# Two bias adds of a graph network on another engine, and the head of the kernel in another order

## The edit

The ten adds of b2 move from GpSimd to VectorE, behind the ten masks that it makes in the stage before. The GCN stage counts two of its signals on one semaphore instead of two. In the head, half of Wk is loaded behind six of the ten row blocks and the row-shaped edge indices behind it, the other half later; the row keys are made in the middle of the norm; four units of K are placed between the turns, with the units of K ordered by row chunk; ScalarE calls Sqrt once ahead of the norm; ScalarE stores only four turned blocks within the norm and six behind it; the sums over equal edges begin two units later (seven units ahead of the first); the cutting of the edge weights moves behind the first comparison of keys.

```diff
--- before.py
+++ after.py
@@ -167,7 +167,7 @@
         norm_steps = [sem(f"norm_{n}") for n in ("stats", "mean_var", "root", "inverse", "turned", "normed", "turned_stored")]
         norms = [0]
 
-        def norm_and_turn(name, xin, hout, arrive, produce=None, ahead=3, turn_banks=(4, 4)):
+        def norm_and_turn(name, xin, hout, arrive, produce=None, ahead=3, turn_banks=(4, 4), held=NB):
 
@@ -219,13 +219,13 @@
                     nc.scalar.activation(sd[0:B, i:i + 1], mv[0:B, i, 1:2], ACT.Sqrt, bias=epst[0:B, :]).then_inc(root, 1)
                     if i >= 1:
                         norm(i - 1)
-                    if i >= ahead + 1:
+                    if ahead + 1 <= i <= ahead + held:
                         store(i - ahead - 1)
                 norm(NB - 1)
-                for i in range(NB - ahead - 1, NB):
+                for i in range(min(NB - ahead - 1, held), NB):
                     store(i)
 
-            def tensor(pe, follow=None, beside=None):
+            def tensor(pe, follow=None, beside=None, order=None):
                 def turn(i):
                     pe.wait_ge(done, past + i + 1)
                     if i >= banks:
@@ -234,6 +234,9 @@
                         last = nc.tensor.transpose(ps[:, bank0 + i % banks, k * B:(k + 1) * B],
                                                    hout[:, i, k * 128:(k + 1) * 128], ident[0:B, 0:B])
                     last.then_inc(turned, 1)
+                if order:
+                    order(turn)
+                    return
                 for i in range(NB + ahead + 2):
                     if i < NB and produce:
                         produce(pe, i)
@@ -249,7 +252,7 @@
 
 
         s_x = [sem(f"x{j}_loaded") for j in range(NB // 2)]
-        s_edges = sem("edges_loaded")
+        s_edges, s_edgerows, s_wk2 = sem("edges_loaded"), sem("edge_rows_loaded"), sem("wk_second_half_loaded")
         s_attr = sem("attr_loaded")
         s_w = [sem(f"w{j}_loaded") for j in range(3)]
         s_par = sem("parameters_loaded")
@@ -298,11 +301,11 @@
         FILL_DMAS = 12
         zeros = view(Mem.zeros, FILL)
 
-        def load_x(queue, dest, part):
+        def load_x(queue, dest, part, pairs=range(NB // 2)):
 
 
             a, b = ((0, 112), (112, B))[part]
-            for j in range(NB // 2):
+            for j in pairs:
                 pair = x[2 * j * B:(2 * j + 2) * B, :].rearrange("(a p) d -> p a d", p=B)
                 queue.dma_start(dest[a:b, 2 * j:2 * j + 2, :], pair[a:b]).then_inc(s_x[j], 16)
 
@@ -310,23 +313,27 @@
             if i % 2 == 0:
                 dve.wait_ge(s_x[i // 2], 32 * times)
 
-        ln0_v, ln0_s, ln0_pe, _, h0_turned = norm_and_turn("ln0", h0, h0, x_block_loaded, ahead=1)
+        ln0_v, ln0_s, ln0_pe, _, h0_turned = norm_and_turn("ln0", h0, h0, x_block_loaded, ahead=1, held=4)
         def ln0_sync(sp):
-            load_x(sp, h0, 0)
+            wk_rows, wk_tile = wk0.rearrange("(k p) n -> p k n", p=128), w[1]
+            load_x(sp, h0, 0, range(3))
+            sp.dma_start(wk_tile[:, :, 0:D // 2], wk_rows[:, :, 0:D // 2]).then_inc(s_w[1], 16)
+            sp.dma_start(e_rowkey[:, 0, :].bitcast(I32), srcrow).then_inc(s_edgerows, 16)
+            sp.dma_start(e_rowkey[:, 1, :].bitcast(I32), dstrow).then_inc(s_edgerows, 16)
+            load_x(sp, h0, 0, range(3, 5))
             sp.dma_start(e_int[:, 0, :], src).then_inc(s_edges, 16)
             sp.dma_start(e_int[:, 1, :], dst).then_inc(s_edges, 16)
-            sp.dma_start(e_rowkey[:, 0, :].bitcast(I32), srcrow).then_inc(s_edges, 16)
-            sp.dma_start(e_rowkey[:, 1, :].bitcast(I32), dstrow).then_inc(s_edges, 16)
+            sp.dma_start(wk_tile[:, :, D // 2:D], wk_rows[:, :, D // 2:D]).then_inc(s_wk2, 16)
             sp.dma_start(e_bounds.rearrange("p a b -> p (a b)"), bounds.to_broadcast([B, 2 * TILES])).then_inc(s_edges, 16)
             for a, b in ((0, 112), (112, B)):
                 sp.dma_start(e_exp[a:b].rearrange("p a b -> p (a b)"), attr[a:b]).then_inc(s_attr, 16)
-            for j, a in ((1, wk0), (0, wq0), (2, wv0)):
+            for j, a in ((0, wq0), (2, wv0)):
                 sp.dma_start(w[j], a.rearrange("(k p) n -> p k n", p=128)).then_inc(s_w[j], 16)
             for a, b in ((bn0s, bn0), (par2s, par2), (par3s, par3)):
                 sp.dma_start(a.rearrange("p a b -> p (a b)"), b).then_inc(s_par, 16)
             sp.dma_start(b1s, b1).then_inc(s_par, 16)
 
-            sp.wait_ge(s_key, 7)
+            sp.wait_ge(s_key, 3)
             sp.dma_start(keys.rearrange("(t b) -> t b", t=TILES // 2), e_rowkey[:, 0, :]).then_inc(s_keysave, 16)
 
         def ln0_gpsimd(pool):
@@ -350,19 +357,24 @@
         def ln0_vector(dve):
             nc.vector.memset(zeros, 0.0).then_inc(s_zero, 1)
             dve.wait_ge(s_const, 10)
-            ln0_v(dve)
-            dve.wait_ge(s_edges, 80)
+            def row_keys(dve, j):
+                if j == 2:
+                    dve.wait_ge(s_edgerows, 32)
+                    for a in range(2):
+                        nc.vector.tensor_copy(e_rowkey[:, 2 + a, :], e_rowkey[:, a, :].bitcast(I32)).then_inc(s_key, 1)
+                if j == 3:
+                    dve.wait_ge(s_key, 2)
+                    nc.vector.scalar_tensor_tensor(out=e_rowkey[:, 0, :], in0=e_rowkey[:, 2, :], scalar=float(N),
+                                                   in1=e_rowkey[:, 3, :], op0=ALU.mult, op1=ALU.add).then_inc(s_key, 1)
+
+            ln0_v(dve, row_keys)
+            dve.wait_ge(s_edges, 48)
             nc.vector.tensor_copy(e_srcf, e_int[:, 0, :]).then_inc(s_key, 1)
             nc.vector.tensor_copy(e_dst, e_int[:, 1, :]).then_inc(s_key, 1)
-            dve.wait_ge(s_key, 2)
+            dve.wait_ge(s_key, 5)
             nc.vector.scalar_tensor_tensor(out=e_key, in0=e_srcf, scalar=float(N), in1=e_dst,
                                            op0=ALU.mult, op1=ALU.add).then_inc(s_key, 1)
             nc.vector.tensor_copy(e_tmp[:, 0:1], e_dummy.bitcast(I32)).then_inc(s_key, 1)
-            for j in range(2):
-                nc.vector.tensor_copy(e_rowkey[:, 2 + j, :], e_rowkey[:, j, :].bitcast(I32)).then_inc(s_key, 1)
-            dve.wait_ge(s_key, 6)
-            nc.vector.scalar_tensor_tensor(out=e_rowkey[:, 0, :], in0=e_rowkey[:, 2, :], scalar=float(N),
-                                           in1=e_rowkey[:, 3, :], op0=ALU.mult, op1=ALU.add).then_inc(s_key, 1)
             nc.vector.tensor_scalar(e_lo, e_srcf, float(FOLD), None, ALU.is_ge).then_inc(s_fold, 1)
             nc.vector.tensor_scalar(e_digit, e_srcf, 2.0 * FOLD, 65280.0, ALU.is_ge, ALU.mult).then_inc(s_fold, 1)
             dve.wait_ge(s_fold, 2)
@@ -376,12 +388,28 @@
                                            op0=ALU.mult, op1=ALU.add).then_inc(s_fold, 1)
 
         def ln0_tensor(pe):
+            def first_keys(turn):
+                for i in range(4):
+                    turn(i)
+                pe.wait_ge(s_w[1], 16)
+                pe.wait_ge(h0_turned[0], h0_turned[1] - NB + 4)
+                qkv0[0](pe, only=0)
+                for i in range(4, 7):
+                    turn(i)
+                qkv0[0](pe, only=1)
+                for i in range(7, NB):
+                    turn(i)
+                pe.wait_ge(s_wk2, 16)
+                qkv0[0](pe, only=2)
+                qkv0[0](pe, only=3)
+
             pe.wait_ge(s_const, 10)
-            ln0_pe(pe)
+            ln0_pe(pe, order=first_keys)
 
         def ln0_scalar(act):
             load_x(act, h0, 1)
             act.wait_ge(s_const, 10)
+            nc.scalar.activation(sd[:, NB - 1:NB], epst[:, :], ACT.Sqrt)
             ln0_s(act)
             act.wait_ge(s_attr, 32)
             nc.scalar.activation(e_exp, e_exp, ACT.Exp).then_inc(s_exp, 1)
@@ -430,10 +458,10 @@
 
         MC = [(m, c0, cn) for m in range(KT) for c0, cn in CHUNKS]
 
-        def turned_units(*terms):
+        def turned_units(*terms, order=None):
 
             return [[(wt[:, k, m * 128:(m + 1) * 128], inp[:, k, c0:c0 + cn]) for wt, inp in terms for k in range(KT)]
-                    for m, c0, cn in MC]
+                    for m, c0, cn in order or MC]
 
         def natural_units(*terms):
             return [[(inp[:, k, i * B:(i + 1) * B], wt[:, k, :]) for wt, inp in terms for k in range(KT)]
@@ -533,14 +561,16 @@
                 return go
             return pe_, run("a"), run("d"), done, ready
 
+        CM = [(m, c0, cn) for c0, cn in CHUNKS for m in range(KT)]
+
         def store_qk0(e, u, bank):
-            m, c0, cn = MC[u % 12]
+            m, c0, cn = CM[u] if u < 12 else MC[u - 12]
             return copy_by(e, (kT if u < 12 else aT)[:, m, c0:c0 + cn], bank[:, 0:cn])
 
         def store_qkv0(e, u, bank):
             return store_qk0(e, u, bank) if u < 24 else copy_by(e, vn[:, u - 24, :], bank)
 
-        qkv0 = products("qkv0", turned_units((w[1], hT)) + turned_units((w[0], hT)) + natural_units((w[2], hT)),
```

(52 more changed lines are left out.)

## The computation

```python
h = jnp.maximum(_layernorm(x, axis=-1), 0.0)      # block 0
K = (h @ Wk)                                      # then Q = h @ Wq, V = h @ Wv
...
h = jnp.maximum(_layernorm(x, axis=-1), 0.0)      # block 1
z = relu(mean(h) @ Wl1.T + h @ Wr1.T + b1)
x = x + mean(z) @ Wl2.T + z @ Wr2.T + b2          # b2: the bias that is added to x early
...
p = jnp.exp(logits + att_bias)                    # block 3: exp(edge_attr_8), summed over equal (src, dst)
```

## Where the time went without the edit

| what | us |
|---|---|
| median of the runs | 1361.08 |
| the profiled execution, its own time | 1358.38 |
| its span | 1356.6 |
| PE / DVE / ACT / POOL busy | 1259.3 / 838.6 / 626.6 / 553.5 |
| first product of K on PE (after 3.40 idle, ended by the load of Wk) | 25.89 |
| row keys made on VectorE until | 21.94 |
| last scatter on POOL begins; the ten adds of b2 | 702.84; 704.79 to 717.05 |
| PE idle in front of the third row block of `x2` | 22.37 |

### Profiler output for the unedited kernel

How to read it: one execution, slowest core, us unless ns; L and a number is a source line. 1 busy time by engine, 2 the same in 40 slices (tenths; PEclk the granted TensorE clock), 3 DMA queues, 4 the chain that set the end, 5 groups by cost and what they waited for, 6 DMA issues and landing times. The chain is left out here.

```text
span 1356.6 us, 19393 instructions
## 1 busy us (share of the span) xinstructions
PE 1259.3 (93%) x7776; PEld 724.0 (53%) x7776; DVE 838.6 (62%) x1374; ACT 626.6 (46%) x997; POOL 553.5 (41%) x246
## 2 busy tenths in 40 slices
PE   5999989999999699999957999969999999999998
PEld 3566763333333445555523444544556777777775
DVE  6897976899999691205002226363118888888885
ACT  5115878999998410010001111142016666666664
POOL 0000000588888788587881000003004444444443
PEclk9999999999999699999988999969999999999999
DMA  7579999411111411313110003071108777777750
GB/s 207 194 214 343 343 339 335 114 3 3 3 3 4 103 3 4 88 10 65 4 4 0 0 0 109 1 158 34 42 13 201 173 176 170 174 194 175 173 133 24
DMA packets 103928, 147.08 MB, mean 108 GB/s; under 512 B 72985, under 2 KB 73615, under 8 KB 101297
## 3 DMA queue, kind: packets, MB, share of 16 engines
q1 hardware_dynamic: 32911, 144.35, 37.8%
q0 software_dynamic: 70720, 1.06, 5.2%
q10 hardware_dynamic: 195, 0.27, 0.1%
HBM read 86.24 MB, written 59.05 MB: 107 GB/s over the span
## 5 line engine op out<-in xcount | busy, mean ns | idle before, releaser
L677 POOL DMA_INDIRECT edge_weights<-mem x170 | 375.8, 2210 | 325.7 <-issue 291.0
L415 PE MATMUL ps<-mem 128*128 128x417 f32 (+2 forms) x816 | 316.0, 543 | 4.5 <-DMA mem<-in_wk 3.4
L1632 POOL TENSOR_TENSOR mem<-mem 125x1250 f32<-125x1250 f32 x40 | 150.6, 3765 | 242.0 <-ACT mem L1724 242.0
L415 PEld LDWEIGHTS ps<-mem 128*128 128x128 f32 (+1 forms) x816 | 153.5, 191 | 143.2 <-issue 139.3
L492 PE MATMUL ps<-mem 125*128 125x417 bf16 (+1 forms) x1040 | 194.1, 348 | 4.0 <-DVE mem L1379 1.6
L1724 ACT ACTIVATE mem<-mem 125x1250 f32<-125x1250 f32 x80 | 108.3, 1353 | 113.2 <-DVE mem L1768 113.1
L492 PEld LDWEIGHTS ps<-mem 125*128 125x128 bf16 x1040 | 100.6, 97 | 97.7 <-issue 3.5
L1768 DVE CUSTOM_DVE_ANT_0 mem<-ps,mem 125x1251 f32<-125x1251 f32 x80 | 113.7, 1459 | 42.8 <-PE ps L1644 28.8
L1129 DVE SCALAR_TENSOR_TENSOR mem<-mem 125x834 f32<-125x834 f32 (+1 forms) x120 | 118.8, 1015 | 19.5 <-ACT mem L1040 18.7
L1048 ACT ACTIVATE mem<-ps,mem 125x834 f32<-125x834 f32 (+1 forms) x120 | 108.7, 964 | 9.9 <-PE ps L934 9.6
L1040 ACT ACTIVATE mem<-mem 125x834 f32<-125x834 f32 (+1 forms) x120 | 112.8, 1000 | 0.0
(11 more groups left out here) (165 smaller groups left out, 1414.0 us busy)
## 6 DMA issues: line engine op xcount, KB each, us to landing
edge_weights<-mem SPq DMA_DIRECT2D x12, 4072.0 KB, 42.8
mem<-edge_weights SPq DMA_DIRECT2D x10, 4375.0 KB
mem<-edge_keys_row SPq DMA_DIRECT2D x10, 1062.5 KB, 5.5
mem<-edge_weights SPq DMA_DIRECT2D x10, 507.8 KB
mem<-in_x SPq DMA_DIRECT2D x10, 448.0 KB
edge_masks<-mem SPq DMA_DIRECT2D x10, 305.2 KB
mem<-edge_masks SPq DMA_DIRECT2D x10, 273.4 KB
edge_weights<-mem POOLq DMA_INDIRECT x170
```

The lines of the kernel that those rows point to most:

```text
L415: last = nc.tensor.matmul(bank(u)[:, 0:right.shape[-1]], left, right, start=(j == 0), stop=(j == len(pairs) - 1))
L677: pool.indirect_dma_start(table, bass.IndirectOffsetOnAxis(ap=widx[:, t:t + 1], axis=0), wsum[:, t, :], None, compute_op=ALU.add).then_inc ...
L1632: nc.gpsimd.tensor_tensor(p, p, weights[i % 2][:, :, 2 * pr + 1], ALU.mult).then_inc(s_wp, 1)
```

## A guess before measuring

Two places were to decide: the `x2` stage and VectorE's chain in the head. Sum: 1361.1 - 24.4 (`x2`) + 3 (head) = 1339.7, say 1339.5 us, range 1331 to 1343.

## Timing with the edit

New time over old: 0.9833, so faster.

| | before | after |
|---|---|---|
| median of the runs, us | 1360.21 (1358.76 to 1361.65, 4 runs) | 1337.22 (1337.10 to 1338.66, 4 runs) |
| the profiled execution, its own time | 1358.38 | 1337.10 |
| its span | 1356.6 | 1335.3 |

The ratio is 0.9833 with a 95% interval of 0.9816 to 0.985: 23.0 us less. (The 1361.08 us stated at the top is the median of three of the four runs of before.)

The account below looks back on a forecast made before the run.

Parts of the forecast that it names:

- the bias adds held up `x2`: `x2` stage: VectorE waits for GpSimd's adds behind the scatters, idling TensorE; moving them takes 24.4 us off the path.
- the new head loses: Head: weight cutting joins VectorE's chain, ranks end near 111.5 instead of 104.3 us, TensorE ends 3 us later.
- The order of events: Head: TensorE gets four units done early, then idles about 10 us before the first sum and loses its head start.
- The term of 3 us: Head: TensorE ends 3 us later than before, added to the forecast sum.
- the 9 us of TensorE's head start: Head: four units between the turns would put TensorE some 9 us ahead; forecast as lost.
- earlier row keys bring little: Head: the key store stays behind every weight in the queue, so key rows still arrive near 40 us.
- the scatters hold up nothing else: GpSimd: the scatters, ending about 705 us, delay nothing besides the bias adds.
- the merged signals of the GCN stage are worth nothing: GCN stage: counting two signals on one semaphore gains nothing.

## Looking back

### Why the prediction was right, and where its sum was off

The prediction was 1339.5 us, in a range of 1331 to 1343, 21.6 us less than the 1361.1 it started from; measured were 1337.22 us, 23.0 less than before. The ten bias adds on VectorE are the gain; the new head takes part of it back.

**The main cause, that the bias adds held up `x2`, was right.** The ten adds of b2 stood on GpSimd behind 170 scatters. VectorE waited 33.75 us for them, and TensorE therefore 22.37 us for VectorE, with a low clock behind the pause. The forecast was that all of it goes, 24.4 us. Measured by the distance from the start of this stage to the first turn behind the third row block, 45.17 us became 20.67: 24.5 us. With the adds moved alone, on the old head, the kernel took 1330.86 us against 1358.61 for the kernel before in the same comparison, 27.8 less; with the adds put back on GpSimd under the new head it took 1370.95, and in its traced run, the slowest of four, the pause was back with 31.27 us. So this move is the cause of the whole gain, and alone it gives more than the whole change.

**That the new head loses was right, its size was not.** The head makes four units of K earlier on TensorE and moves the cutting of the edge weights on VectorE behind the first comparison of keys. The forecast was that VectorE's counting of equal edges (the ranks) then ends at 111.5 us instead of 104.3, that TensorE's check of the ranks waits for it, and that it comes 3 us later; it moved from 108.82 to 114.72 us, +5.9. The order of events held: TensorE got its units of K done early, then stood 12.50 us (the forecast had about 10) until VectorE had cut the edge weights, which had been moved behind a wait of 13.12 us for the key rows. The term of 3 us was mis-sized by two things. The key rows came at 42.05 us instead of 39.77, where the forecast had them unmoved "near 40 us", so the ranks ended at 113.69 us, 2.2 later than forecast. And the check didn't wait for them: TensorE ran without a gap from its first sum and reached it 1.0 us after the ranks' end, because behind the pause it had run at half its clock, which cost 2.6 us on one sum and two units. Without that it would have been there at about 112.1 us and would have waited, so the low clock is worth about 1 us here; this is an estimate from these rows. The 2.2 and the 1.0, less the 0.3 that the forecast allowed between ranks and check, are the missing 2.9 us.

With the cutting put back in front of the first comparison, the check was reached at 107.87 us, and beside the changed kernel on the same chip the kernel took 1330.34 us against 1339.55: the late cutting costs 9.2 us in this pair, 7.8 of it at the check. And of the 9 us of TensorE's head start nothing is left without it either: with the old head and the adds moved the check came at 108.10 us, and that kernel took 1330.86 us where the new head with the early cutting, in the same comparison, took 1335.76.

**That earlier row keys bring little was right, by the queue.** The row keys were ready at 19.53 us instead of 21.94, but their store was started at 25.53, behind the loads of all weights (SP starts all of these; only the last 13 rows of each block of `x` are loaded by ScalarE), and the first load of key rows only at 35.48, when the store had landed. The Trainium skill ("DMA: Bandwidth & Descriptors", queues, rings and completion order) says that on each DMA engine descriptors are consumed in ring order and that a DMA's semaphore increment lands only after that engine's earlier writes. By that rule, the trace agrees: the store of 83 KB took 9.95 us until SP went on, with two weights of 1024 KB started at 17.52 and 18.05 us in front of it. No run took these weights away, so that they are what the store waited for is not shown.

**That the scatters hold up nothing else was right for the changed kernel,** where they end about 717 us and no wait of TensorE names them. It hid a coupling, though: with the adds on GpSimd, the later head also made the scatters end later (the last began at 718.6 us instead of 702.8), and the new head alone cost 12.3 us, not 3 and not 6. That the merged signals of the GCN stage are worth nothing was right: the stretch with that stage takes 184.95 us with them and without.

**What the sum left out on the other side** was the clock behind pauses that the change doesn't touch: after the same 8.57 us pause in the norm of block 3, eight products took 3.60 us instead of 5.21. Together with another 0.7 us between head and `x2` this gave back 2.7 us in the trace. The head's 2.9 us too few and these 2.7 us too many nearly cancel, so the trace's span is 21.3 us shorter where the terms of the forecast added up to 21.4. That closeness is luck: in another trace of the same changed kernel the eight products took 5.30 us, and the forecast named neither term.

### What to carry to other kernels

Small work in the program of an engine with a long queue of other work gets that queue's end as its start; when the profile shows a wait of tens of microseconds for a group of short instructions, look where they stand in their engine's order, and move them into an idle stretch of another engine. A piece of work that fits in a wait should be in front of the wait: moved behind it, 7.2 us of cutting put the check of the ranks 6.9 us later in one pair of traces and 7.8 in another, whatever TensorE had gained ahead. An earlier result was worth nothing here, since its store was still started behind the same loads in the same queue.

### What the runs showed of the hardware that was not expected

The clock comes back after equal pauses at different points, in one and the same program too. In the norm of block 3, behind a pause of 8.57 us, the trace of before has four transposes in 1.07 us and the eight products behind them in 5.21. In the traces of the changed kernel and of all six experiments the four transposes took 0.62 us, but the eight products took 3.60 in two of them and 5.29 or 5.30 in the other five. The changed kernel is on both sides: 3.60 in its first trace, 5.30 in its second, whose timeline of PE and view by windows are

```profile
888.03 0.62 PE L234 MATMUL ps<-mem 125*128 125x125 f32 x4 [1.92 <-ACT mem L214]
888.48 5.30 PE L443 MATMUL ps<-mem 128*125 128x512 f32 x8
```

```profile
890.00:891.00 1.00, 1.00 (x2) 0.33 (x1) 0.00 (x0) 0.00 (x0) 0.00 (x0) 0.50 0.11 10
```

The granted clock was 1.00 during the transposes and 0.50 in this stretch, in which TensorE is busy throughout; it had waited 1.92 us just before the transposes. So up to 2 us between two traces can come from here with no edit near it.

The kernel before differed by 14 us between two chips (1358.61 and 1372.77 us), while the changed kernel took 1337.22 us in its first set of runs and 1339.55 on the second of these chips. The first scatter of the changed kernel started at 261.4 us in the first trace and at 273.3 in the one from that chip, though the SP queue began the zeroing of the table at 96.84 and 97.13 us; it was through with issuing it at 229.6 and 236.3. With the early cutting it is the same: 89.87 to 266.1 us there, 89.82 to 251.7 on the other chip. So the stretch of the zeroing DMAs took longer there, and that is hidden only when nothing waits for the scatters.
